# Early-fusion embedding: twelve dummy products in place of two in three early steps of the fusion attention

### Which function is being tuned?

```python
def _L0_attn_ref(x, Wq, bq, Wk, bk, Wv, bv, Wo, bo):
    DIM = 64
    HEADS = 4
    HEAD_DIM = DIM // HEADS
    SCALE = HEAD_DIM ** (-0.5)
    B, N, C = x.shape
    ...
    q = heads((x @ Wq.T + bq).astype(jnp.float32))
    k = heads((x @ Wk.T + bk).astype(jnp.float32))
    v = heads((x @ Wv.T + bv).astype(jnp.float32))
    attn = jnp.einsum('bhnd,bhmd->bhnm', q, k) * SCALE
    attn = jax.nn.softmax(attn, axis=-1)
    out = jnp.einsum('bhnm,bhmd->bhnd', attn, v)
    ...
    return out @ Wo.T + bo
...
h = jnp.concatenate([h_image, h_text], axis=1)
h = h + _L0_attn_ref(_layernorm(h, axis=-1), ...)
h = h + _L0_ffn_ref(_layernorm(h, axis=-1), ...)
```

### Which lines change?

A constant names a count of 12 and the samples 1, 2 and 3. In the steps that project these samples the dummy products into the bank of Q are twelve instead of two; all other steps keep two, and so do the dummies into the bank of the transposed scores. Thirty dummy products are added in all.

```diff
@@ -1643,6 +1643,7 @@
     SCALE = 1.0 / float(np.sqrt(A_DH))
     WIDE = A_TENSORS * SEQP
     BIAS_ROWS = A_BIAS[1] + 1
+    BURST, BURST_AT = 12, (1, 2, 3)
 
     with ExitStack() as ctx:
         def sb(name, shape, dtype=F32):
@@ -2101,7 +2102,7 @@
                     if live(m):
                         if m >= 1:
                             pe.wait_ge(q_cut, m)
-                        warm.run(pe, of_q[:], 2)
+                        warm.run(pe, of_q[:], BURST if m in BURST_AT else 2)
 
                 def step(n):
                     project_k(n + 2)
```

### What does the profiler show before the change?

One profiled execution on the slowest core, in us unless ns is written; L12 is line 12 of the kernel. 1 busy time (PEld: TensorE's weight loads), 2 busy tenths in 40 slices (PEclk: granted clock), 3 DMA queues, 4 the chain that ended last, 5 costly groups with the idle time before them and its releaser, 6 DMA issues. The chain is left out here.

```text
span 2338.2 us, 59088 instructions
## 1 busy us (share of the span) xinstructions
PE 2116.1 (91%) x20401; PEld 1735.9 (74%) x20401; DVE 1734.7 (74%) x5336; ACT 1418.7 (61%) x3034; POOL 1144.8 (49%) x1520
## 2 busy tenths in 40 slices
PE   6999999955999999999999995399999996999998
PEld 6999999955888888888888885266666664666665
DVE  4655555435788888888888886558888874888888
ACT  2222222211788888888888886446666655666663
POOL 4333333212677777777777775523333324443441
PEclk8999999975999999999999997569999996999999
DMA  3000003000000000000000000000000000000000
GB/s 92 15 14 13 13 13 81 12 1 0 2 3 3 2 3 2 3 2 2 2 3 2 3 2 1 1 1 2 2 1 2 2 2 2 10 9 9 9 9 11
DMA packets 38897, 21.16 MB, mean 9 GB/s; under 512 B 28696, under 2 KB 38040, under 8 KB 38554
## 3 DMA queue, kind: packets, MB, share of 16 engines
q1 hardware_dynamic: 38654, 17.97, 3.1%
HBM read 14.60 MB, written 3.36 MB: 8 GB/s over the span
## 5 line engine op out<-in xcount | busy, mean ns | idle before, releaser
L452 PE MATMUL im_c<-im_a_hi,im_w 128*128 128x256 f32 (+2 forms) x1920 | 427.3, 317 | 14.2 <-POOL im_a_lo L362 14.2
L452 PEld LDWEIGHTS im_c<-im_a_hi,im_w 128*128 128x128 f32 x1920 | 320.6, 190 | 31.3 <-POOL im_a_lo L362 14.4
L452 PE MATMUL im_c<-im_a_lo,im_w 128*128 128x256 f32 (+2 forms) x960 | 302.9, 315 | 0.0
L1099 POOL TENSOR_TENSOR tx_KB<-tx_KF,tx_head_rows 128x1248 fp32r<-128x1248 f32 x128 | 290.2, 2267 | 23.2 <-PE tx_scores_t L1442 15.2
L356 POOL TENSOR_TENSOR im_rstd<-im_var_eps,im_power 128x4 f32<-128x4 f32 x64 | 68.7, 1073 | 282.7 <-DVE im_var_eps L291 282.7
L917 DVE TENSOR_REDUCE tx_mpad<-tx_scores 77x8 fp32r<-77x616 f32 x256 | 202.1, 789 | 2.7 <-PE tx_maxT L1430 1.9
L285 DVE BATCH_NORM_STATS2 im_stats<-im_h 128x6 f32<-128x128 f32 (+1 forms) x192 | 47.6, 302 | 190.1 <-ACT im_h L397 110.8
L452 PEld LDWEIGHTS im_c<-im_a_lo,im_w 128*128 128x128 f32 x960 | 182.3, 190 | 8.3
L1261 ACT ACTIVATE tx_PT<-tx_scores_t 77x624 f32<-77x624 f32 x256 | 176.0, 688 | 16.9 <-PE tx_scores_t L1442 4.6
L1442 PE MATMUL tx_scores_t<-tx_QP,tx_KB 128*77 128x78 f32 x2048 | 183.9, 240 | 0.0
L1442 PEld LDWEIGHTS tx_scores_t<-tx_QP,tx_KB 128*77 128x77 f32 x2048 | 172.4, 150 | 9.1 <-issue 0.3
(11 more groups left out here) (321 smaller groups left out, 6107.9 us busy)
## 6 DMA issues: line engine op xcount, KB each, us to landing
im_x<-x SPq DMA_DIRECT2D x16, 384.0 KB, 3.4
out<-h SPq DMA_DIRECT2D x32, 64.0 KB
tx_toks<-x_txt SPq DMA_DIRECT2D x1, 1925.0 KB
im_raw<-L_tok_conv_w SPq DMA_DIRECT2D x1, 1280.0 KB, 8.6
out<-h SPq DMA_DIRECT2D x32, 38.5 KB
im_raw<-L_tok_conv_w SPq DMA_DIRECT2D x1, 960.0 KB, 4.6
im_raw<-L_tok_conv_w SPq DMA_DIRECT2D x1, 640.0 KB, 5.8
tx_raw_W<-L_txt_W SPq DMA_DIRECT2D x2, 256.0 KB, 6.6
```

The costliest lines, as they stand in the source:

```text
L452: last = pe.matmul(acc[:, :, d0:d1], w[c][:, slot, part], img[:, b0_:b1_, d0 + shift:d1 + shift, kj:kj + J], start=opens, stop=closes)
L1099: pool.tensor_tensor(KB[:, q % 2, t], KF[:, t].bitcast(F32).unsqueeze(1).broadcast_to([P, HPT, QW]), head_rows[:].unsqueeze(2).broadcast_t ...
```

### What were the times without the change?

| what | value |
|---|---|
| time, median of 3 runs (lowest, highest) | 2316.54 us (2314.62, 2319.65) |
| the profiled execution's span | 2338.2 us |
| PE busy in it | 2116.1 us (91%) |
| DVE busy | 1734.7 us (74%) |
| ACT busy | 1418.7 us (61%) |
| POOL busy | 1144.8 us (49%) |
| dummy products into the bank of Q | 128, the first at 1500.3 us, the last at 1910.8 us |

### What did the forecast say?

TensorE was taken to bound the attention. Six steps of 6.15 us (36.9) plus burst extras of 4.3 and two at 2.1 made 45.4 us against 60.2, a gain of 15 to 16: 2301 us, range 2297 to 2314.

### What happened to the run time?

The edit hardly moved the run time (+0.33%).

| | before | changed |
|---|---|---|
| time, median (lowest to highest) | 2316.26 us (2314.62 to 2319.65), 6 runs | 2323.69 us (2322.34 to 2324.41), 6 runs |
| ratio, 95% interval | | 1.0033 [1.0024, 1.0043] |
| span of the profiled execution | 2338.2 us | 2322.4 us |
| its mean granted clock | 0.938 | 0.947 |

The kernel became 7.4 us slower, where 15 to 16 us less were forecast. Yet the profiled execution of the changed kernel is 15.8 us shorter than that of the kernel before. Both are true: 2322.4 us is a usual execution of the changed kernel (its six timed spans are 2320.4 to 2322.5), while 2338.2 us lies 19 us above the slowest of the six timed executions of the kernel before.

What follows compares the result with a forecast made beforehand.

Steps and rivals of the forecast that it cites:

- TensorE bounds the attention and has no slack there: Attention stage: TensorE is busy for all of 5.00 us per stretch behind 1505, so added products lie on the path.
- A burst raises the clock: Attention, samples 1 to 3: 5.1 us of dense products bring 2.4 GHz; first burst 0.6, only second 0.2, third 0.07.
- ordinary steps do not bring the clock: Attention up to about 1563: some 57 us of full activity with short products, weight loads and small waits left it at 0.50.
- The prediction's other evidence: Experts, products mostly 512 wide: clock 0.50 in 1963 to 1966, 1.00 in 1975 to 1978, some ten microseconds on.
- from the first burst to sample 7 the kernel now takes 60.2 us: Attention, 1506.00 to 1566.18: 60.2 us before; 45.4 us if the first burst raises the clock, a gain of 15 to 16.
- The terms of the cost: Ten added 512-column products per burst, all on TensorE's path: 4.3 us more at the lower clock, 2.1 at the higher.
- The rival that the prediction named: Attention: no burst raises the clock, three bursts cost 12.8 us on a path without slack, 2329 us; chance 0.13.
- its lower form: Same rival, no burst raising the clock, but the rise stays where it is in time: 2323 us; within the chance 0.13.

### Why was the prediction wrong?

The main cause: the gain that the bursts were to bring is there already in the usual execution of the kernel before. Where the clock rises early with pairs only, it does so some 11 us after the dummies of sample 1 and not 58, and so the bursts bring next to nothing, while their products lie in full on TensorE's path. Three bursts at samples 31, 32 and 33, with the clock long at 1.00, made the kernel 6.55 us slower (2322.97 against 2316.42 us); the same three at samples 1 to 3 made it 7.4 us slower (2323.69 against 2316.26 us). The early rise itself was traced in two kernels whose instructions up to sample 30 and sample 59 are those of the kernel before; for the unchanged kernel it is concluded from its times and clocks, since both of its profiled executions rose late.

**TensorE bounds the attention and has no slack there: right.** A step with a burst took 8.32 us and one without 6.15, and the group of twelve lasts just that much more than a pair (2.77 less 0.61 us).

**A burst raises the clock: right in the traces, as far as they go.** The prediction held that dense 512-column products bring the clock where ordinary steps do not. In all three profiled executions with a burst at sample 1 or 2 the granted clock went from 0.50 to 1.00 inside the first burst (at 1510.9, 1509.6 and 1514.7 us; the last is 10.0 us after the dummies of sample 1, close to the 10.6 and 10.8 us without a burst, and shows little by itself), and from the first burst to sample 7 the changed kernel took 44.6 us, where 45.4 or a little less were forecast. But that ordinary steps do not bring the clock was wrong: in two of five profiled executions without an early burst it rose at 1517.3 and 1515.5 us, in the other three at about 1563. The prediction's other evidence varies in the same way: in the experts the clock rose 9.7 us after the first 512-column product in the profiled execution of the kernel before (1963.6 to 1973.3 us) and 4.0 us after it in that of the changed kernel (1950.6 to 1954.6).

**The step that failed: "from the first burst to sample 7 the kernel now takes 60.2 us".** This was read from the one profiled execution and subtracted from a median of other executions. That execution was one with a late rise. Of so late a rise nothing is seen in the timed ones: profiled once more, the unchanged kernel took 2338.80 us at a mean clock of 0.938, and its ten other executions took 2314.84 to 2316.98 us at 0.947 to 0.949; the profiled executions that rose early had 0.947 to 0.948. From the dummies of sample 1 to those of sample 63 a late execution takes 404.6 us and an early one without an early burst 384.3, added products left out; these 20 us are most of the distance between the span of 2338.2 us and the timed median of 2316.5. That distance was there before the result was known: 22 us, more than the whole forecast gain of 15. It should have been asked what the execution on the page lost and the timed ones did not, and the candidate was the very stretch that the sum drew on.

**The terms of the cost.** They were near: 4.3 us was set for a burst at the lower clock and 2.1 for one at the higher, 8.5 us for the three; the groups lasted 3.65 us more (the clock rises inside, and no burst ran at the lower clock as a whole) and 2.16 more. Twice 2.16 and 3.65 are 8.0 us; the change measured 7.4, with an interval from 5.6 to 10.0. With the first burst alone the kernel was 3.2 us slower (2319.61 us), and taking away the second and third gave back 4.1 us of an expected 4.3. With the second and third alone it was 4.9 us slower (2321.28 us), where the traced groups add 4.7.

**The rival that the prediction named** had the right sign and, in its lower form, the right size, 2323 us against 2323.69 measured, but by luck: it was a case in which no burst raises the clock, now at about 1563 us. In the trace of the changed kernel it rises inside the first burst; without a burst it rose some 7 us later in the two traces with an early rise.

**What stays open.** First, why the profiled executions of code without an early burst rose late in three of five cases, while none of the executions without a profile looks as late: of 39 of the unchanged kernel in the experiments 37 took 2318.03 us or less, one 2321.29 at a mean clock of 0.945 and one, on the other chip, 2323.77 at 0.944, perhaps with a rise in between. Profiling alone doesn't bring the late rise, since two such profiles rose early; that it makes it likelier is not excluded. Nor was it kept apart from being first: the execution that was profiled stands first in the series of every experiment, and in the series without a profile too the unchanged kernel's slowest is the first (2319.65 us of 6, 2321.29 of 28). One distance separates the traces. Towards the end of the text branch the clock falls to 0.50, and from that fall to the dummies of sample 1 it is 71.9, 71.9 and 72.0 us in the three that rose late, and 74.5 and 74.7 in the two that rose early (in the kernel before the fall is at 1434.1 and the dummies at 1506.0). So what differs is there before the attention's first dummies run. No experiment moved this distance, so that it decides isn't shown. In the trace with bursts at samples 2 and 3 it is 71.9 as well, so there the burst may have spared a late rise.

Second, the size of what the first burst brings in usual executions. In the traces the clock comes some 7 us sooner (3.4 to 4.0 us after the start of sample 1's dummies, not 10.6 to 10.8) than in those that rose early without it, which pays its 3.4 us back: from sample 1 to sample 63 the kernel with the first burst alone took 384.5 us, the early ones without it 384.3. Timed, it cost 3.2 us. Either the timed executions of the kernel before rise sooner still than the two traced ones, or the stages around differ. They do in the traces: from the dummies of sample 63 to the end these took between 423.6 and 427.6 us, and the clock, which falls behind the attention, stays at 0.50 for 41 us in the shortest and for 51 us in the longest. So a single trace can't decide over 3 us.

The Trainium skill, page "TensorE: Matmul & The Clock Gate", section "What you observe", puts the variation of the point at which the clock rises at 500 ns either way from run to run. The section behind it, "What's actually happening", says that this point depends on where the first product falls, and that for modelling the ramp is under 1% of a typical kernel's time. The traces agree that it varies from run to run, and by far more than the page has it: the same instructions rose at 1515.5 and at 1562.7 us. The distances of some 72 and 74.6 us above fit the dependence on where the first product falls, without proving it. The difference between the two, some 20 us of 2316, is 0.9%. The forecast gain was a part of this difference, and such a gain must be checked against more than one execution.

### What carries over to other kernels?

Before a profile is subtracted from, compare the profiled execution's own time with the timed median: if they differ by more than the effect that is forecast, find the stretch that makes the difference first, since a change that cures it may change only the profiled execution. Dummy products that bring TensorE's clock up can pay only where the clock stays low in the usual execution; on an engine with no slack each costs its full length, 0.22 us for 512 columns at the higher clock here (2.16 us for ten). A control that puts the same work where it can bring nothing tells cost from benefit in one run.

### What did the runs show of the hardware?

TensorE's granted clock stayed at 0.50 through some 57 us in which the engine was busy all the time with products of 64 to 512 columns, and in another execution of the same instructions it was at 1.00 after 11 us of them. The stretches from 1520 to 1560 us show it: 40.00 of 40.00 us busy at 0.50 in the one, and 39.80 of 40.00 busy at 1.00 in the other. In the eight profiled executions the mean granted clock tells the two apart: 0.938 to 0.940 for the three late rises, 0.947 to 0.948 for the five early ones.
